# Feature sums moved partly inside the routing, and position tiles' results gathered back in groups of two, four and two batches

### Which function is being tuned?

```
# block 0: mixture of 8 experts, one chosen for each token
h = layernorm(x) * (1 + cb) + sb                 # "feats"
e = argmax(h @ centroids.T)
y = h + relu((norm(h) * gamma[e] + beta[e]) @ w1[e] + b1[e]) @ w2[e] + b2[e]
out = alpha * y + (1 - alpha) * h                # = h + alpha * (y - h)
x = x + gb * out                                 # so x += gb * feats, and x += gb * alpha * (expert part)

# block 1: mixer of 3 attention layers, then
h = layernorm(x) * (1 + cb) + sb
t = argmax(position_code @ sign(tile_sigs).T)    # one tile for each position, the same for all batches
x = x + gb * (h @ W[t].T + b[t])
```

### What was edited?

- Experts: VectorE does all 16 feature sums. The first halves of batches 0 to 6 are summed inside the routing, each one turn behind its batch. The other nine come behind the tile table and behind the copies of the first two experts' weights. GpSimd has none.
- Position tiles: the results go to three DRAM buffers for two, four and two batches, and are gathered in these groups. The gathers of the first group stand among the units of batches 2 to 4, the second group's from batch 6 on. The additions of the first group stand in VectorE's loop behind batch 5, and SyncE then sends those two batches out ahead of its stores of batches 6 and 7.
- ScalarE normalises all three parts of a batch; VectorE's share of that, the last part, is gone. The reloads of the two reused row buffers are issued one batch earlier.

```diff
-        BY_VECTOR = (NB - 2) * HALVES
@@ experts, VectorE
+                def features_summed(b, h):
+                    f, x = (half_at(t, b * HALVES + h) for t in (feats, k.x))
+                    dve.wait_ge(rows_ready, b + 1)
+                    st.done(nc.vector.tensor_tensor(f, f, row_of(k.gb0[:, b, :]), ALU.mult))
+                    nc.vector.tensor_tensor(x, x, f, ALU.add).then_inc(f_added, 1)
...
                         gates(b)
                         gate_rows(b)
+                    if real(b - 1):
+                        features_summed(b - 1, 0)
                     if real(b + 1):
                         choices(b + 1)
...
-                dve.wait_ge(rows_ready, BY_VECTOR // HALVES)
-                for g in range(BY_VECTOR):
-                    f, x = half_at(feats, g), half_at(k.x, g)
-                    st.done(nc.vector.tensor_tensor(f, f, row_of(k.gb0[:, g // HALVES, :]), ALU.mult))
-                    nc.vector.tensor_tensor(x, x, f, ALU.add).then_inc(f_added, 1)
...
                 weights(e[0], 0)
                 weights(e[1], 1)
+                for b in range(NB):
+                    features_summed(b, 1)
+                features_summed(NB - 1, 0)
                 last_hidden(0, e[0], 0)
@@ experts, GpSimd
-                for g in range(BY_VECTOR, NB * HALVES):
-                    features_scaled(g)
-                    features_added(g)
@@ position tiles
+        RETURNS = ((0, 2), (2, 6), (6, NB))
+        returned = lambda n: next(i for i, (start, end) in enumerate(RETURNS) if start <= n < end)
+        back = [m.sb(f"ti_back{i}", [P, CPB, end - start, D]) for i, (start, end) in enumerate(RETURNS)]
...
@@ SyncE
+                    if n == NB - 3:
+                        sp.wait_ge(x_done, CPB)
+                        for b in order[0:2]:
+                            for h in two:
+                                sp.dma_start(*by_batch(b, h)).then_inc(k.stored, 16)
                 for h in two:
-                    sp.wait_ge(x_done, CPB + (h + 1) * GC)
-                    for b in order[FOUR:FOUR + 2]:
-                        sp.dma_start(*by_batch(b, h)).then_inc(k.stored, 16)
+                    sp.wait_ge(x_done, 2 * CPB + (h + 1) * GC)
+                    sp.dma_start(*by_batch(order[NB - 2], h)).then_inc(k.stored, 16)
@@ VectorE
+                def added_back(i, c):
+                    dve.wait_ge(gathered[c // 2], by_pool(gathered[c // 2]) + (i + 1) * 32)
+                    nc.vector.tensor_tensor(x_returned(i, c), x_returned(i, c), back_at(i, c), ALU.add).then_inc(x_done, 1)
...
-                        if n + 1 < NB:
-                            last_part_normalised(n + 1)
                         tile_result(n * UNITS + 1)
...
                         tile_result(n * UNITS + 2)
-                    for i in two:
+                        if n == NB - 3:
+                            for c in range(CPB):
+                                added_back(0, c)
+                    for i in (1, 2):
                         for c in range(CPB):
...
@@ ScalarE
-                                if u < UNITS - 1:
-                                    tile_normalise(n + 1, u)
+                                tile_normalise(n + 1, u)
                     for h in two:
-                        act.wait_ge(x_done, (h + 1) * GC)
-                        for b in order[0:FOUR]:
+                        act.wait_ge(x_done, CPB + (h + 1) * GC)
+                        for b in order[2:6]:
                             act.dma_start(*by_batch(b, h)).then_inc(k.stored, 16)
                     for h in two:
-                        act.wait_ge(x_done, CPB + (h + 1) * GC)
-                        for b in order[FOUR + 2:NB]:
-                            act.dma_start(*by_batch(b, h)).then_inc(k.stored, 16)
+                        act.wait_ge(x_done, 2 * CPB + (h + 1) * GC)
+                        act.dma_start(*by_batch(order[NB - 1], h)).then_inc(k.stored, 16)
@@ GpSimd
                 def tiles():
-                    for i in range(FOUR * UNITS + 1):
+                    FIRST_GATHER, SECOND_GATHER = 2 * UNITS + 1, 6 * UNITS
+                    for i in range((NB - 1) * UNITS):
                         tile_scaled(i)
+                        if FIRST_GATHER <= i < FIRST_GATHER + CPB:
+                            gather(0, i - FIRST_GATHER)
+                        if i > SECOND_GATHER:
+                            gather(1, i - SECOND_GATHER - 1)
+                    for c in range(2, CPB):
+                        gather(1, c)
                     for c in range(CPB):
-                        gather(0, c)
-                        tile_scaled(FOUR * UNITS + 1 + c)
-                    for c in range(CPB):
-                        gather(1, c)
+                        gather(2, c)
```

More of the change, by code:

```diff
@@ L1292, in attention @@
         FOUR, HELD = NB // 2, 6
-        back = [m.sb(f"ti_back{i}", [P, CPB, FOUR, D]) for i in two]
+        RETURNS = ((0, 2), (2, 6), (6, NB))
+        returned = lambda n: next(i for i, (start, end) in enumerate(RETURNS) if start <= n < end)
+        back = [m.sb(f"ti_back{i}", [P, CPB, end - start, D]) for i, (start, end) in enumerate(RETURNS)]
         m.sb("ti_behind_back", [P, (bytes_of(WIDE + SUBS) - 2 * 4 * CPB * FOUR * D) // 4])
@@ L1299, in attention @@
         t_hT = [t[:].rearrange("p b d -> p (b d)")[:, i * G:(i + 1) * G] for t in (k.ca1, k.sa1) for i in two]
-        tile_y = [nc.dram_tensor(f"tile_y{i}", [TROWS * P, FOUR * D], F32).ap() for i in two]
+        tile_y = [nc.dram_tensor(f"tile_y{i}", [TROWS * P, (end - start) * D], F32).ap() for i, (start, end) in enumerate(RETURNS)]
         tokens = lambda t: [t[s][:].rearrange("p (c d) -> p c d", d=D) for s in two]
@@ L1322, in attention @@
         t_ = lambda name: m.sem("ti_" + name)
-        (weights_ready, bias_loaded, t_stats_ready, t_rstd_ready, t_shift_ready, t_xn_ready, t_last_ready, t_xT_ready, t_hT_ready,
+        (weights_ready, bias_loaded, t_stats_ready, t_rstd_ready, t_shift_ready, t_xn_ready, t_xT_ready, t_hT_ready,
          y_ready, y_biased, y_scaled, y_last, x_done) = (t_(n) for n in (
-             "weights_ready", "bias_loaded", "stats_ready", "rstd_ready", "shift_ready", "xn_ready", "last_ready", "xT_ready", "hT_ready",
+             "weights_ready", "bias_loaded", "stats_ready", "rstd_ready", "shift_ready", "xn_ready", "xT_ready", "hT_ready",
              "y_ready", "y_biased", "y_scaled", "y_last", "x_done"))
@@ L1329, in attention @@
         first_loaded, second_loaded, next_loaded, later_loaded = k.rows_by_queue[0:4]
-        y_stored = [k.rows_by_queue[4 + min(n, 2) + n // FOUR] for n in range(NB)]
+        y_stored = [k.rows_by_queue[i] for i in (4, 5, 6, 6, 6, 6, 7, 7)]
         scattered, gathered = [k.rows_by_pool[i] for i in (0, 0, 0, 0, 1, 1, 2, 3)], k.rows_by_pool[4:8]
@@ L1363, in attention @@
         t_bank, y_bank = lambda i: k.ps[i % 2], lambda i: k.ps[2 + i % 2]
-        x_four = lambda i, c: k.x[:].rearrange("p (s g c) d -> p g s c d", s=2, c=CPB)[:, 2 * i:2 * i + 2, :, c, :]
-        back_four = lambda i, c: back[i][:, c, :, :].rearrange("p (g s) d -> p g s d", s=2)
+        x_returned = lambda i, c: k.x[:].rearrange("p (s g c) d -> p g s c d", s=2, c=CPB)[:, RETURNS[i][0] // 2:RETURNS[i][1] // 2, :, c, :]
+        back_at = lambda i, c: back[i][:, c, :, :].rearrange("p (g s) d -> p g s d", s=2)
         by_batch = lambda b, h: (out[b].rearrange("(c p) d -> p c d", p=P)[:, h * GC:(h + 1) * GC, :], k.x[:, b * CPB + h * GC:b * CPB + (h + 1) * GC, :])
@@ L1424, in _ @@
                             sp.wait_ge(y_last, u + 1)
-                        to = tile_y[n // FOUR].rearrange("(r p) w -> p r w", p=P)[:, part, n % FOUR * D:(n % FOUR + 1) * D]
+                        i = returned(n)
+                        at = n - RETURNS[i][0]
+                        to = tile_y[i].rearrange("(r p) w -> p r w", p=P)[:, part, at * D:(at + 1) * D]
                         sp.dma_start(to, rows[n][:, part, :]).then_inc(y_stored[n], 16)
-                    if n in (2, 3):
-                        again = n + 4
+                    if n in (1, 2):
+                        again = n + 5
                         sp.wait_ge(scattered[again], by_pool(scattered[again]) + 16 * CPB)
@@ L1469, in weights_copied @@
                     last.then_inc(weights_ready, 1)
[L1471 to L1475, removed]
                 def tile_result(i):
@@ L1511, in tiles @@
                         tile_result(n * UNITS + 2)
-                    for i in two:
+                        if n == NB - 3:
+                            for c in range(CPB):
+                                added_back(0, c)
+                    for i in (1, 2):
                         for c in range(CPB):
-                            dve.wait_ge(gathered[c // 2], by_pool(gathered[c // 2]) + (i + 1) * 32)
```

(9 more changed lines are left out.)

### What does the profiler show before the change?

One profiled execution on the slowest core, in us unless ns is written; L12 is line 12 of the kernel. 1 busy time (PEld: TensorE's weight loads), 2 busy tenths in 40 slices (PEclk: granted clock), 3 DMA queues, 4 the chain that ended last, 5 costly groups with the idle time before them and its releaser, 6 DMA issues.

```text
span 1844.1 us, 65037 instructions
## 1 busy us (share of the span) xinstructions
PE 1572.4 (85%) x27934; PEld 1151.9 (62%) x27934; DVE 1456.0 (79%) x3919; ACT 927.7 (50%) x1937; POOL 710.8 (39%) x628
## 2 busy tenths in 40 slices
PE   6777366099959999999999999999999999999763
PEld 4344255099946776666677666777776677677542
DVE  4998564767657888888889888888988988988875
ACT  4887476166624444554444454444445544444362
POOL 0777545644523124225223424412522522431355
PEclk9888555599979999999999999999999999999886
DMA  9620012333300000000000100000000000000437
GB/s 263 148 92 1 21 58 75 98 88 101 92 20 3 14 3 14 14 3 14 15 3 9 20 3 9 9 15 3 14 14 3 15 14 3 10 8 2 108 102 230
DMA packets 88607, 79.70 MB, mean 43 GB/s; under 512 B 22416, under 2 KB 77040, under 8 KB 88064
## 3 DMA queue, kind: packets, MB, share of 16 engines
q1 hardware_dynamic: 70736, 46.17, 9.4%
q0 software_dynamic: 10848, 25.70, 4.8%
q10 hardware_dynamic: 6736, 3.66, 0.7%
HBM read 46.74 MB, written 34.01 MB: 44 GB/s over the span
## 4 chain that ended last, share of the span: by engine, by line
PE 53%; DVE 11%; ACT 4%; issue 2%; DMA 1%; DVEq 0%; POOL 0%; POOLq 0%; another core or an unknown queue 0%; ACTq 0%
PE psum L1985 9%; PE psum L1907 8%; PE psum L1876 5%; PE psum L1885 4%; PE psum L1948 2%; PE psum L1954 2%; PE psum L1899 2%; PE psum L1956 2%; PE psum L1864 2%; PE psum L1958 2%; PE psum L1957 2%; PE psum L1968 2%; PE psum L1892 2%; PE psum L1949 2%; PE psum L1857 2%
## 5 line engine op out<-in xcount | busy, mean ns | idle before, releaser
L1907 PE MATMUL psum<-attn_w,at_qa 128*128 128x128 f32 x1536 | 200.6, 285 | 0.0
L1769 POOL TENSOR_TENSOR at_xres<-at_xn,attn_rows 128x512 f32<-128x512 f32 x32 | 40.9, 1279 | 401.8 <-DVE at_xn L368 401.8
L1907 PEld LDWEIGHTS psum<-attn_w,at_qa 128*128 128x128 f32 x1536 | 182.7, 195 | 5.8 <-issue 0.5
L1985 PE MATMUL psum<-at_vT,attn_w 128*128 128x512 f32 x384 | 179.1, 609 | 7.0 <-ACT at_vT L1714 6.9
L1559 DVE TENSOR_SCALAR at_kb<-at_kf,const 128x512 f32<-128x512 f32 x192 | 180.5, 1000 | 0.0
L1774 POOL TENSOR_TENSOR at_xn<-at_sqk,attn_rows 128x512 f32<-128x512 f32 x48 | 63.7, 1326 | 200.2 <-DVE at_sqk L368 200.2
L1565 DVE STREAM_TRANSPOSE at_vb<-at_vT 32x512 uint32<-32x512 uint32 x192 | 134.7, 701 | 1.9
L1686 ACT ACTIVATE at_qa<-at_qf,const 128x512 f32<-128x512 f32 x192 | 127.4, 712 | 1.6
L1730 ACT ACTIVATE at_qa<-psum,attn_bf 128x512 f32<-128x512 f32 x192 | 122.4, 678 | 10.9 <-PE psum L1985 6.6
L1581 DVE TENSOR_TENSOR at_weights<-psum,const 128x1024 f32<-128x1024 f32 x96 | 115.5, 1204 | 11.8 <-PE psum L1876 11.2
L1876 PE MATMUL psum<-at_qa,at_kb 64*64 64x64 f32 x6144 | 113.7, 224 | 11.6 <-issue 7.2
(11 more groups left out here) (311 smaller groups left out, 3896.6 us busy)
## 6 DMA issues: line engine op xcount, KB each, us to landing
ex_rows<-sorted_x SPq DMA_DIRECT2D x71, 129.0 KB
ti_rows<-tile_rows SPq DMA_DIRECT2D x8, 640.0 KB
x<-in_L_attn_x SPq DMA_DIRECT2D x8, 512.0 KB, 7.2
tile_rows<-in_L_attn_x SPq DMA_DIRECT2D x8, 512.0 KB
x<-token_y POOLq DMA_DIRECT2D x8, 512.0 KB
tile_y<-ti_rows SPq DMA_DIRECT2D x16, 192.0 KB
out<-x ACTq DMA_DIRECT2D x12, 256.0 KB
expert_w<-in_L_ffn_w SPq DMA_DIRECT2D x1, 2048.0 KB, 14.2
```

The source lines that it names most:

```text
L1907: last = mm(bank(f.s, 1)[:, c * D:(c + 1) * D], hidden[f.s][:, t, c * P:(c + 1) * P], k.w2[:, f.l, t, :], start=(t == 0 and c == 0), stop= ...
L1985: mm(bank(f.s, c), k.w1[:, f.l, c * P:(c + 1) * P], hT[f.s][:], start=True, stop=True).then_inc(hid_ready, 1)
```

### How fast was the old version?

| | before |
|---|---|
| median of 3 runs (lowest, highest) | 1842.16 us (1840.6, 1844.91) |
| profiled execution, its own time | 1845.99 us |
| its span | 1844.1 us |
| PE busy | 1572.4 us (85%) |
| DVE busy | 1456.0 us (79%) |
| ACT busy | 927.7 us (50%) |
| POOL busy | 710.8 us (39%) |

### Did it help?

Run time stayed within half a per cent, down by 0.37%.

The changed kernel takes 1835.1 us (median of 20 runs, 1829.54 to 1843.92), the kernel before 1842.0 us on the same chips (median of 20 runs). The ratio is 0.9963, with a 95% interval of 0.9953 to 0.9974: 6.8 us less, between 4.8 and 8.7. The forecast was 13.1 us less, with 1834.0 as the upper end of its range, so the direction was right and the size was about twice too large.

What follows compares the result with a forecast made beforehand. Two stretches were to decide: TensorE's 12.98 us wait for the first expert weights, and the kernel's end. Gains of 11.6 and 1.5 us made 13.1 us less, 1829.0 us; range 1824.5 to 1834.0.

Steps and rivals of the forecast that it cites:

- 11.6 us off TensorE's wait for the first weights: Expert stage: weights copied ahead of the remaining sums let TensorE start its first hidden layer about 11.6 us earlier.
- The seventh sum inside the routing: Expert stage: standing directly ahead of the tile table, it moves table, padding and loads by 1.38 us.
- Six sums were to fit in VectorE's idle time: Routing: VectorE idles 4.82 us ahead of a batch's choices, so six of seven feature sums should fit there.
- The nine remaining sums: Behind the first weight copies: nine sums of 1.38 us end near 359.5, at most 1 us lost.
- Counting 1.38 us for one sum: Feature sums on VectorE: undisturbed, a multiplication and an addition of 0.69 us each, 1.38 together.
- GpSimd's last gathers: Kernel's end: the last group's eight gathers run from about 1824 to 1834.5, against 1833.25 before.
- The smaller last group: Behind the last additions: the last pair (1.29 us) halves, and half the bytes remain to leave in 6.6 us.
- The additions inside the tile loop: Position tiles: the first group's additions, some 2.8 us, enter VectorE's tile loop.
- 1.05 us of dropped normalisations: Position tiles: VectorE's tile loop loses its 1.05 us normalisations, set against the additions entering it.
- 1.5 us net for the tail: Kernel's end: later gathers and added loop work against a shorter finish, taken as 1.5 us net gain.
- The strongest way to slower: Seven sums delay routing (about 10 us), tail's gathers and additions cost 5 more: about 1845 us; chance of slower 0.02.

### Why the time fell, and by half of what was forecast

**The main cause.** The kernel got faster because VectorE's feature sums no longer stand between the tile table and the copies of the first expert weights. TensorE's first hidden layer starts at 358.55 us instead of 369.95, and the attention layers start 11.35 us earlier (their first transfer is issued at 512.27 instead of 523.62). With the experts' part of the change alone the kernel took 9.0 us less than before (between 5.5 and 12.7). The position tiles' part does the opposite: alone it made the kernel 3.5 us slower (ratio 1.0019, 1.0003 to 1.0034). The two give -5.5 us, and 6.8 less, between 4.8 and 8.7, was measured for both together.

Point by point:

- *The forecast took 11.6 us off TensorE's wait for the first weights.* Right in size: 11.4 in the pair of traces, and 11.0 in the mean of five traces with the new experts' part against three with the old, counted from the last batch's choices. But the delay of 1.38 us in it came from elsewhere, which is luck. The seventh sum inside the routing was to move the tile table by one sum; the table came 2.4 us earlier instead. VectorE's waits between these choices and the table, of 1.80, 0.39, 0.45 and 0.57 us in the kernel before, are not in the changed kernel's trace, and no run tests why. The row loads came 1.8 us later all the same, since the eight padding stores ahead of them took 14.20 us of SyncE's queue instead of 10.46. The limit there is now these stores and loads, not VectorE: the weights lie ready for 13 us before the first rows land.
- *Six sums were to fit in VectorE's idle time.* Right in the mean, and not in each execution: from the first batch's choices to the last batch's the routing took 98.4 to 99.7 us in the traces with the old experts' part, and 96.5 to 102.6 with the new one. The two long traces are about 3 us over the old mean, and each has a wait of 6.5 to 7.5 us for TensorE's result while GpSimd issues a row of scatters. Whether the sums bring that about is not shown. The 4.82 us that was read as idle time was such a wait in part: TensorE's matmuls had ended by about 325.2, and VectorE started at 326.93.
- *The nine remaining sums were to end near 359.5 and cost at most 1 us.* They ended at 356.4, and VectorE then waited 4.26 us for TensorE. They cost nothing. Counting 1.38 us for one sum was also right only because GpSimd has none now. Before, while GpSimd did four of them, an operation of VectorE's sums took 1.74 us in the middle of the stretch, and 0.69 after the change. The Trainium skill says the same ("SBUF — State Buffer", section "Who interferes with whom"): a VectorE instruction with two SBUF inputs contends with a GpSimd instruction that reads SBUF. The trace agrees, with 1.74 us against 0.69.
- *GpSimd's last gathers were to end about 1.2 us later by its order of work.* Right as counted from the last unit's result: 1.05 us further behind it. The forecast took that result's own time as unchanged, and it came 4.8 us later in the loop.
- *The smaller last group was to help behind the last addition, half of 6.6 us.* Right: 3.6 us instead of 6.6.
- *The additions inside the tile loop were put at 2.8 us, with 1.05 us of dropped normalisations against them.* This step failed, in its size and in its offset. The eight additions took 3.58 us and made the loop 3.5 us longer: with them moved behind the loop, the next-to-last result came 46.6 us after the second batch's first, as in the kernel before (46.5), instead of 50.1. The same figures show that the dropped normalisations, which ScalarE does now, gave nothing back: 46.6 us without them on VectorE, 46.5 with them. The loop is a ring through VectorE, ScalarE and TensorE. Ahead of a batch's second unit, from the second batch on, VectorE waited 0.8 to 1.4 us for TensorE in the kernel before (once not at all), and 1.7 to 2.4 in the changed one until the additions, so the 1.05 us taken off VectorE at that place became waiting. What is put in where ScalarE waits for VectorE costs nearly in full.
- *Nothing in the forecast stood for what the gathers do to TensorE's results.* This is the other half of the failed step. The changed order lets GpSimd issue gathers back to back while TensorE does its last units, and the results of its last units then reach VectorE late. The last unit's result came 1.06 us behind the one before it in the kernel before, 2.31 in the changed kernel, and 7.2 in three other kernels with the new groups. With the gathers held back until all results were there, it was 1.07 again, and the kernel was as fast as the changed one (0.9957 of before) though its last gather stood 2.8 us further behind the last result. With a run of eight gathers and nothing else put into the kernel before, the last result came 8.2 us later in the loop and the kernel took 5.3 us more, part of which can be GpSimd's other order of work.
- *All of this was taken as 1.5 us net for the tail.* The terms that it names, each counted once, give about 1 us instead: 1.25 and 2.8 - 1.05 lost, 0.65 and 3.3 gained. The difference is small beside what was measured.

So the tail's forecast was 1.5 us gained and its measurement 3.5 us lost (between 0.6 and 6.3), which is about 5 of the 6.3 us by which the forecast was off. The rest lies within what the experts' part alone leaves open (9.0 us measured against 11.6). The strongest way to slower was named with two pieces: routing delayed by 10 us, which did not come in the mean, and a tail that costs 5, which came in part.

What stays open is how the gathers hold TensorE's results up. Data traffic was heavy in the hold-up of the tail: in the kernel with the additions behind the loop, over 1798 to 1809 us, the queue table of the trace says (packets, MB, share of the 16 engines):

```profile
q0 software_dynamic: 584, 1.87, 56.1%
q1 hardware_dynamic: 1328, 0.66, 20.4%
```

q0 is GpSimd's gathers. But heavy traffic is neither needed nor enough. The kernel before has the same hold-up in the experts' routing, where GpSimd issues indirect scatters one after the other. Its timeline, 290 to 304 us:

```profile
293.61 1.09 PE L1172 MATMUL psum<-const,ex_fT 128*128 128x128 f32 x4
...
294.77 0.96 POOL L1045 DMA_INDIRECT sorted_x<-ex_rows,ex_pos  x1 [0.59 <-issue]
...
302.37 0.96 POOL L1045 DMA_INDIRECT sorted_x<-ex_rows,ex_pos  x1 [0.30 <-issue]
302.78 0.60 ACT L1113 ACTIVATE ex_feats<-psum 128x512 f32<-128x512 f32 x1 [8.34 <-remote]
302.78 0.29 DVE L924 COPY ex_aff<-psum 128x32 f32<-128x32 f32 x2 [10.71 <-remote]
```

TensorE's matmuls end at 294.70 by their record. ScalarE and VectorE, which both wait for them, start together at 302.78, 8 us later, and the DMA engines were busy for only 28% of 294.8 to 302.7 us (101 GB/s). In the tail of the same kernel, over 1795 to 1805 us, they were busy for 81% (235 GB/s), with a scaling between every two gathers, and VectorE never waited over 0.96 us for TensorE. What all the hold-ups have in common is a row of indirect transfers issued back to back. That points to their issuing and not to their traffic; no run varied the one alone.

### What carries over to other kernels?

Put work that nobody waits for behind the copy that feeds the next engine; the waiting engine's idle time (here 12.98 us on TensorE) then forecasts the gain of that stretch well (11.4 us). In a loop that goes round through three engines, ask for each piece which engine waits at that place: a piece added where another engine waits can cost nearly all of its time (3.5 of 3.58 us here), and a piece removed where the engine itself waits can give nothing. Before indirect gathers are moved earlier, look at what still computes beside them, since gathers that gain on GpSimd's queue may be lost again on the results that the last of them wait for.

### What was not expected of the hardware?

- TensorE's result reached VectorE 6 to 7 us late while GpSimd issued one indirect gather after the other, 1.26 us apart. Spread among scalings, as in the kernel before, the same gathers did not do this (1.06 us between the last two results). In the routing of the kernel before, a row of indirect scatters went with a result 8 us late, at 28% busy DMA engines.
- The Trainium skill says ("SBUF — State Buffer", section "Who interferes with whom") that TensorE and ScalarE never wait on anyone, and that a DMA never contends with a compute engine. That section is on SBUF ports, and no run shows whether the hold-up is at a port. But the time at which TensorE's result was there for VectorE did depend on the gathers: it came 1.07 us behind the one before with them held back, 7.24 us with them running in the variant with VectorE's normalisation, and 2.31 in the changed kernel. For this case the measurement decides.
- Eight plain stores from SyncE's queue took 8.7 to 10.6 us to issue in the three kernels with the old experts' part, and 13.8 to 14.8 us in the five with the new one, beside scatters of GpSimd in both. In the kernel before GpSimd had paused for 3.78 us ahead of them, up to 338.77; in the changed one its scatters ran without a break from 326.63 on. Why the stores were slower was not tested.
